# A decoder layer on eight cores: skip and residual written into open PSUM sums, fewer window copies, two weight loads moved in the queue

**Profiler page.** How to read it: one execution, slowest core, us unless ns; L and a number is a source line. 1 busy time by engine, 2 the same in 40 slices (tenths; PEclk the granted TensorE clock), 3 DMA queues, 4 the chain that set the end, 5 groups by cost and what they waited for, 6 DMA issues and landing times.

```text
span 87.4 us, 1516 instructions; the slowest of 8 cores (85.5 to 87.4 us)
## 1 busy us (share of the span) xinstructions
PE 75.8 (87%) x490; PEld 60.8 (70%) x490; DVE 58.3 (67%) x187; ACT 41.8 (48%) x105; POOL 41.0 (47%) x76
## 2 busy tenths in 40 slices
PE   4999897899989999999899499996799999999500
PEld 1384695578666697657753399995799999999400
DVE  3798648443986994399567436797657575775970
ACT  5380929800046986274081477743758436335000
POOL 5326882040463955023661999195398940000040
PEclk9999999759999999999999999999999999999985
DMA  0979607999994005600038029000000000000003
GB/s 11 148 250 322 217 9 238 192 276 315 307 324 164 0 0 130 234 0 0 8 48 304 8 37 295 28 0 0 0 8 4 0 0 0 8 0 0 0 0 120
DMA packets 3336, 8.74 MB, mean 100 GB/s; under 512 B 496, under 2 KB 1664, under 8 KB 3328
## 3 DMA queue, kind: packets, MB, share of 16 engines
q1 hardware_dynamic: 3328, 8.65, 33.5%
HBM read 8.36 MB, written 0.28 MB: 99 GB/s over the span
## 4 chain that ended last, share of the span: by engine, by line
PE 43%; DVE 28%; DMA 8%; ACT 8%; issue 6%; POOL 3%; POOLq 1%; SPq 0%; DVEq 0%
PE ps L1264 5%; PE ps L999 5%; PE ps L1265 5%; PE ps L1270 4%; DMA arev<-decay_rows 4%; DMA toep<-arev 4%; PE ps L992 3%; POOL rstd L353 3%; DVE cmat L765 3%; PE ps L994 3%; PE ps L993 3%; PE ps L1102 2%; ACT hh L568 2%; DVE hbuf L904 2%; PE ps L1008 2%
## 5 line engine op out<-in xcount | busy, mean ns | idle before, releaser
L393 POOL TENSOR_TENSOR wl<-raw,wh 128x512 fp32r<-128x512 f32 x21 | 26.9, 1303 | 12.4 <-ACT wh L452 12.4
L353 POOL TENSOR_TENSOR rstd<-rstd,minus_half 128x1 f32<-128x1 f32 x8 | 4.4, 553 | 23.5 <-DVE rstd L591 23.3
L1264 PE MATMUL ps<-xh,wh 128*128 128x256 f32 x56 | 13.9, 282 | 0.5 <-ACT xh L545 0.5
L1265 PE MATMUL ps<-xh,wl 128*128 128x256 f32 x56 | 13.8, 280 | 0.0
L999 PE MATMUL ps<-still 128*128 128x512 bf16 x37 | 11.4, 440 | 1.3 <-DVE still L598 1.3
L452 ACT ACTIVATE wh<-raw 128x512 fp32r<-128x512 f32 x21 | 12.0, 617 | 0.0
L568 ACT ACTIVATE hh<-hbuf 128x256 fp32r<-128x256 f32 x14 | 5.9, 418 | 11.8 <-DVE hbuf L904 11.8
L908 DVE TENSOR_TENSOR hl<-hbuf,hh 128x256 fp32r<-128x256 f32 x14 | 6.8, 488 | 6.8 <-ACT hh L568 6.8
L1264 PEld LDWEIGHTS ps<-xh,wh 128*128 128x128 f32 x56 | 10.5, 188 | 0.7 <-ACT xh L545 0.7
L1265 PEld LDWEIGHTS ps<-xh,wl 128*128 128x128 f32 x56 | 10.5, 188 | 0.0
L992 PE MATMUL ps<-wh,hh 128*128 128x256 f32 x28 | 8.1, 290 | 1.2 <-DVE hl L908 1.2
(11 more groups left out here) (206 smaller groups left out, 150.4 us busy)
## 6 DMA issues: line engine op xcount, KB each, us to landing
raw<-in_moe_w SPq DMA_DIRECT2D x7, 768.0 KB, 7.9
win<-in_win_t SPq DMA_DIRECT2D x1, 512.0 KB, 6.2
toep<-arev SPq DMA_DIRECT2D x2, 256.0 KB, 3.1
sw<-in_smallw SPq DMA_DIRECT2D x1, 334.0 KB, 6.6
row<-in_rows SPq DMA_DIRECT2D x1, 259.0 KB, 7.1
x_tm<-in_x SPq DMA_DIRECT2D x1, 256.0 KB, 2.9
cx_t<-in_ctx_t SPq DMA_DIRECT2D x1, 256.0 KB, 7.3
wout<-in_wout_t SPq DMA_DIRECT2D x1, 256.0 KB, 7.5
```

Of the source, the lines that this page charges most:

```text
L353: gp.tensor_tensor(rstd[:, t:t + 1], rstd[:, t:t + 1], minus_half[:], ALU.pow)\
L393: gp.tensor_tensor(wl[e][:, m], raw[:, e % RAW_SLOTS, m], wh[e][:, m].bitcast(F32), ALU.subtract).then_inc(s_wl, 1)
L1264: te.matmul(o, wh[e][:, m, c, fs], xh[:, c, :], start=m + c == 0, stop=False)
L1265: te.matmul(o, wl[e][:, m, c, fs], xh[:, c, :], start=False, stop=False)
```

**Timings so far.**

| what | value |
|---|---|
| median of 3 runs | 89.03 us (88.69 to 92.06) |
| the profiled execution's own time | 89.08 us |
| its span, core 6 (slowest) | 87.4 us |
| spans of cores 0 to 7 | 85.8, 86.7, 85.9, 86.6, 85.5, 86.0, 87.4, 87.1 us |
| TensorE busy, core 6 | 75.8 us (87%) |
| VectorE busy | 58.3 us (67%) |
| ScalarE busy | 41.8 us (48%) |
| GpSimd busy | 41.0 us (47%) |

**Computes.**

```python
xn = layernorm(x) * ln_g + ln_b
xz = xn @ W_in.T + b_in
x_proj, z = split(xz, 2);  z = silu(z)
B_proj = x_proj @ W_B.T * dt.mean()                 # 16 states
x_mean = causal depthwise conv of B_proj with the mean decay of each state
y = x_mean @ W_C.T + D_skip * x_proj
y = (y * z) @ W_out.T + b_out
x1 = layernorm(x + y + x)                           # the residual enters twice
```

**Modification.** The skip term is written by ScalarE into the two `MIX` banks, scaled by `D_skip`, and twice `x` plus `b_out` by VectorE into the two `OUT` banks. Both write over sums which TensorE has opened with matmuls of zeros (`still`), so the later matmuls add to them. `skip_diag` and the matmuls with it, and the residual matmuls, are gone. The z projection has two banks in place of one; its first half stands ahead of the convolution, its second half behind it. The `MIX` and `OUT` banks change places. The window copies are six on each engine, on 32 or 64 partitions, in place of eight. The loads of `wc` and `wout` move from before the decay store to behind the Toeplitz loads, ahead of the context tile's.

```diff
+BY_VECTOR = [(0, 2, 0), (0, 2, 2), (0, 1, 1), (1, 1, 1), (0, 1, 3), (1, 1, -1)]
+BY_SCALAR = [(2, 2, 0), (2, 2, -2), (3, 1, -1), (2, 1, -1), (3, 1, -3), (2, 1, 1)]
...
-    XT, XP, ZP, CONV, DECAY_SUM, GATES = (0, 1), (2, 3), 4, 5, 6, 7
-    SMALL, MIX, OUT = CONV, XT, XP
+    XT, XP, ZP, CONV, DECAY_SUM, GATES = (0, 1), (2, 3), (4, 7), 5, 6, 7
+    SMALL, MIX, OUT = CONV, XP, XT
...
-    def window(w, l):
-        n = T if w + l < LB else 1
+    def window(w, n, shift):
+        l = LB - 1 - w - shift
+        tiles = T if w + l < LB else 1
         first = LB + w + l
-        return (xwin[(LB - 1 - l) * BR:(LB - l) * BR, :, first:first + LB * (n - 1) + 1:LB, :],
-                ps[w * BR:(w + 1) * BR, SMALL, BP_COL:BP_COL + n * NS].rearrange("p (t g s) -> p g t s", t=n, g=SG),
-                dt_mean[w * BR:(w + 1) * BR, 0:1])
+        src, dst = slice(w * BR, (w + n) * BR), slice((w + shift) * BR, (w + shift + n) * BR)
+        return (xwin[dst, :, first:first + LB * (tiles - 1) + 1:LB, :],
+                ps[src, SMALL, BP_COL:BP_COL + tiles * NS].rearrange("p (t g s) -> p g t s", t=tiles, g=SG),
+                dt_mean[src, 0:1])
...
 # SyncE
             sp.dma_start(arev[S:].rearrange("(i j) s -> i (j s)", i=NS), zpad[:]).then_inc(s_pad, 16)
-            sp.dma_start(wc[:], wc_t).then_inc(s_wc, 16)
             sp.dma_start(row[:], rows.partition_broadcast(P)).then_inc(s_row, 16)
             sp.dma_start(cx_t[:], ctx_t.rearrange("(c p) n -> p c n", p=P)).then_inc(s_cxt, 16)
-            sp.dma_start(wout[:], wout_t).then_inc(s_wout, 16)
...
             for i in range(2):
                 sp.dma_start(toep[:, i], bass.AP(arev.tensor, (1 - i) * P * NS, [[NS, P], [NS, BR], [1, NS]]))\
                     .then_inc(s_toep[i], 16)
+            sp.dma_start(wc[:], wc_t).then_inc(s_wc, 16)
+            sp.dma_start(wout[:], wout_t).then_inc(s_wout, 16)
             sp.dma_start(ctb[:], ctx.rearrange("(t p) d -> p t d", p=P)).then_inc(s_ctb, 16)
...
 # ScalarE
-            for w in range(LB // 2, LB):
-                for l in range(LB):
-                    dst, src, step = window(w, l)
-                    sc.activation(dst, src, ACT.Identity, scale=step).then_inc(s_xwa, 1)
-            act.wait_ge(s_zp, KC)
+            for w, n, shift in BY_SCALAR:
+                dst, src, step = window(w, n, shift)
+                sc.activation(dst, src, ACT.Identity, scale=step).then_inc(s_xwa, 1)
+            act.wait_ge(s_begun, T + KC)
+            for c in range(KC):
+                sc.activation(ps[:, MIX[c], 0:S], xp_t[:, c, :], ACT.Identity, scale=col[:, C_DSKIP + c:C_DSKIP + c + 1])\
+                    .then_inc(s_skip, 1)
             for j in range(KC):
-                sc.activation(z_t[:, j, :], halves(ZP)[:, j, :], ACT.Silu,
+                act.wait_ge(s_zp, j + 1)
+                sc.activation(z_t[:, j, :], ps[:, ZP[j], 0:S], ACT.Silu,
                               bias=col[:, C_BIN + KC + j:C_BIN + KC + j + 1]).then_inc(s_zc, 1)
...
 # VectorE
-            for c in range(KC):
-                v.tensor_scalar(skip_diag[:, c, :], ident[:], col[:, C_DSKIP + c:C_DSKIP + c + 1], None, ALU.mult)\
-                    .then_inc(s_skip, 1)
...
-            for w in range(LB // 2):
-                for l in range(LB):
-                    dst, src, step = window(w, l)
-                    v.tensor_scalar(dst, src, step, None, ALU.mult).then_inc(s_xwv, 1)
+            for w, n, shift in BY_VECTOR:
+                dst, src, step = window(w, n, shift)
+                v.tensor_scalar(dst, src, step, None, ALU.mult).then_inc(s_xwv, 1)
             dve.wait_ge(s_row, 16)
-            v.scalar_tensor_tensor(x_tm[:], x_tm[:], 2.0, b_out_row.unsqueeze(1).broadcast_to([P, T, D]),
-                                   ALU.mult, ALU.add).then_inc(s_x2b, 1)
+            dve.wait_ge(s_begun, T)
+            for t in range(T):
+                v.scalar_tensor_tensor(ps[:, OUT[t], 0:D], x_tm[:, t], 2.0, b_out_row, ALU.mult, ALU.add).then_inc(s_x2b, 1)
...
 # TensorE
+            def begin(bank):
+                return te.matmul(ps[:, bank, 0:D], still[:, 0:P], still[:, 0:D], start=True, stop=False)
+            for t in range(T):
+                begin(OUT[t]).then_inc(s_begun, 1)
...
             project_b(0)
-            project_z(0, 0)
             pe.wait_ge(s_xpv, 1)
             project_b(1).then_inc(s_bp, 1)
-            project_z(0, 1)
             for c in range(KC):
-                project_z(1, c)
+                begin(MIX[c]).then_inc(s_begun, 1)
+            for c in range(KC):
+                project_z(0, c)
...
 # behind the convolution
-            pe.wait_ge(s_skip, KC)
             for c in range(KC):
-                te.matmul(ps[:, MIX[c], 0:S], skip_diag[:, c, :], xp_t[:, c, :], start=True, stop=False)
-            def residual(t):
-                pe.wait_ge(s_x2b, 1)
-                te.matmul(ps[:, OUT[t], 0:D], ident[:], x_tm[:, t, :], start=True, stop=False)
-            residual(0)
+                project_z(1, c)
             pe.wait_ge(s_wc, 16)
             pe.wait_ge(s_xe, 1)
+            pe.wait_ge(s_skip, KC)
             for c in range(KC):
                 te.matmul(ps[:, MIX[c], 0:S], wc[:, c * P:(c + 1) * P], xe[:].rearrange("p a r -> p (a r)"),
                           start=False, stop=True).then_inc(s_mix, 1)
-            residual(1)
             pe.wait_ge(s_wout, 16)
+            pe.wait_ge(s_x2b, T)
             for t in range(T):
                 for c in range(KC):
                     pe.wait_ge(s_y, c + 1)
...
+            pe.wait_ge(s_zc, KC)
             gate_inputs(1)
```

More of the change, by code:

```diff
@@ L140, in build @@
     z_t = mixer("z_t", [P, KC, S])
-    skip_diag = mixer("skip_diag", [P, KC, P])
     xwin = mixer("xwin", [P, SG, LB + NB, LB])
@@ L248, in build @@
     (s_zpad, s_half, s_ones, s_ident, s_masks, s_still, s_block, s_steps, s_inv, s_prio, s_hrow,
-     s_hones, s_cleared, s_vone, s_xwz, s_tri, s_all, s_future, s_ibf, s_hcol, s_nfloor, s_gbias, s_hwide, s_floor) = (
+     s_hones, s_cleared, s_vone, s_xwz, s_tri, s_future, s_ibf, s_hcol, s_nfloor, s_gbias, s_hwide, s_floor) = (
         sem(f"made_{n}") for n in ("zpad", "minus_half", "ones", "ident", "row_masks", "still",
                                    "block_mean", "power_steps", "inv_d", "prio", "head_rows", "head_ones",
-                                   "gates_and_rows_cleared", "value_ones", "windows_cleared", "to_here",
-                                   "all_before", "future", "ident_bf", "head_cols", "norm_floor",
+                                   "gates_and_rows_cleared", "value_ones", "windows_cleared", "triangles",
+                                   "future", "ident_bf", "head_cols", "norm_floor",
                                    "gate_biases", "head_wide", "floor_begun"))
-    (s_edt, s_ea, s_la, s_expo, s_pow, s_dsum, s_dblock, s_dpick, s_dmean, s_dtm, s_dtmc, s_skip, s_xt, s_xtv, s_xta,
+    (s_edt, s_ea, s_la, s_expo, s_pow, s_dsum, s_dblock, s_dpick, s_dmean, s_dtm, s_dtmc, s_skip, s_begun, s_xt, s_xtv, s_xta,
      s_xp, s_xpa, s_xpv, s_zp, s_zc, s_bp, s_xwv, s_xwa, s_conv, s_xsel, s_xm, s_xe, s_mix, s_y, s_o, s_x2b) = (
@@ L260, in build @@
                          "decay_blocks", "decay_picked", "decay_mean", "dt_mean_summed", "dt_mean_copied",
-                         "skip_diag_made", "x_turned", "x_scaled_by_vector", "x_scaled_by_scalar", "x_projected",
+                         "x_skipped", "sums_begun", "x_turned", "x_scaled_by_vector", "x_scaled_by_scalar", "x_projected",
                          "x_projected_by_scalar", "x_projected_by_vector", "z_projected", "z_gated", "bproj_summed",
@@ L371, in _ @@
             select(to_here[:], s_tri, 1, 0.0, ALU.is_ge, 0, [[1, P]], -1)
-            gp.memset(all_before[:], -1.0).then_inc(s_all, 1)
+            gp.memset(all_before[:], -1.0).then_inc(s_tri, 1)
             gp.memset(to_turn[:], 0.0).then_inc(s_cleared, 1)
@@ L647, in _ @@
                             ALU.mult, ALU.add).then_inc(s_xtv, 1)
-            dve.wait_ge(s_ident, 2)
-            for c in range(KC):
-                v.tensor_scalar(skip_diag[:, c, :], ident[:], col[:, C_DSKIP + c:C_DSKIP + c + 1], None, ALU.mult)\
-                    .then_inc(s_skip, 1)
             v.tensor_reduce(state_mask[:], ident[:].rearrange("p (m s) -> p s m", s=LB), X, ALU.add)\
@@ L1045, in _ @@
                 last.then_inc(s_xp, 1)
+            def begin(bank):
+                return te.matmul(ps[:, bank, 0:D], still[:, 0:P], still[:, 0:D], start=True, stop=False)
+            for t in range(T):
+                begin(OUT[t]).then_inc(s_begun, 1)
             def project_z(j, c):
-                last_ = project(halves(ZP)[:, j, :], KC + j, c)
+                last_ = project(ps[:, ZP[j], 0:S], KC + j, c)
                 if c == KC - 1:
@@ L1087, in _ @@
             gate_inputs(0)
-            pe.wait_ge(s_xwv, LB * LB // 2)
-            pe.wait_ge(s_xwa, LB * LB // 2)
```

(5 more changed lines are left out.)

**Estimate beforehand.** The prediction took VectorE's wait for the context tile on the slowest core, core 7, as the bound: a span of 87.1 to 87.4 us plus about 1.6 us between span and time, given as 88.6 us, range 87.1 to 89.9.

**Effect.** New time over old: 1.024, so slower.

The changed kernel takes 91.4 us (median of 5, 91.05 to 94.12) against 89.15 us before (median of 5, 88.69 to 92.39): ratio 1.024, 95% interval 1.018 to 1.029. It is slower, by 1.8% at the least, and outside the range. The execution whose profile is shown took 93.58 us, more than the median, so its rows show where time goes, and the size of the change is taken from the ratios.

What follows compares the result with a forecast made beforehand.

Steps and rivals of the forecast that it cites:

- The time is set by the slowest core, and there by VectorE's wait for the context tile: First stage, core 7: VectorE idles 1.51 us until the context tile lands; claimed as the wall for all cores once TensorE is freed.
- Core 6 drops to some 86 us and core 7 stays at 87.1 to 87.4: Forecast core spans: core 6 gains about 1.5 to 2 us in the first stage; core 7 is held by the context tile.
- 1.6: Time in us, about, that the forecast added between the slowest core's span and the kernel's time.
- The store of the decay means lands 0.9 to 1.2 us earlier: First stage's decay store, 3.51 us on core 6: expected earlier because the wc and wout loads leave the queue ahead of it.
- The context tile lands 0 to 0.3 us later: Context load, now behind wc and wout (384 KB, 1.2 us at 332 GB/s), with the store landing 0.9 to 1.2 us earlier.
- A core ends 65.5 us behind the start of the statistics: From the start of the second stage's layer norm statistics to the end: cores 6 and 7 both took 65.5 to 65.6 us.
- The strongest way to a slower kernel: Rival: decay store has fixed latency, lands no earlier; context tile comes 1.2 us later, giving 90.1 us; chance of slower 0.09.

**Why the prediction was wrong.**

The prediction said 88.6 us (no difference within 2%) and the kernel took 91.4, by the ratio 2.4% more than before.

**The main cause.** TensorE waits for VectorE's gating ahead of the mixer's output projection, and VectorE waits for the context tile. The change takes the skip and residual matmuls out of this stretch and lets the tile come later. TensorE then sits idle, on the slowest core for 3.26 us where it had been 0.17, and its granted clock falls to 0.50 (1.2 in place of 2.4 GHz), there from 23 to 33 us. That the lost clock costs the time was shown with eight matmuls of zeros put into that wait and nothing else altered: the kernel then took 1.000 (0.990 to 1.010) of the time before in one run and 1.001 (0.994 to 1.009) in another, where the change without them took 1.024 (1.018 to 1.029) and 1.022 (1.011 to 1.033). With and without were run on different chips, each beside the kernel before. Two cores, one in each kernel, with nearly the same start of the layer norm's statistics (22.53 and 22.65 us) end at 91.9 us without these matmuls and at 88.1 with them; the difference seen in the 3.8 us between is the clock, 0.50 up to 33 us in the one and 1.00 in the other. The 3.8 us are of one core in an execution of 93.58 us and not the size of the effect on the median. The Trainium skill says, in "TensorE: Matmul & The Clock Gate", section "HAM oscillation — how this bites in real kernels", that a wait for a DMA between bursts of matmuls makes the clock gate throttle again, so that the next burst starts cold. The traces agree in part: in two executions of the changed kernel seven cores fell to half clock between 14 and 36 us, six of them behind a wait of 1.84 to 3.26 us ahead of the output projection, while a core with a wait of 2.35 us kept its clock.

**Point by point.**

- *The time is set by the slowest core, and there by VectorE's wait for the context tile.* Right as to the wait, but not as to all that it costs, as said below. With VectorE's sum over this tile moved behind the gating the kernel took 89.03 us, 0.988 (0.977 to 0.998) of the kernel before, and TensorE's wait was 0.25 us on the core that had waited 3.26.
- *Core 6 drops to some 86 us and core 7 stays at 87.1 to 87.4.* The other way about: core 6 took 87.4 and core 7 86.2, and the slowest were cores 5 (91.9) and 1 (90.5). Even as worked out, 87.1 to 87.4 and 1.6 are 88.7 to 89.0 and not 88.6.
- *The store of the decay means lands 0.9 to 1.2 us earlier.* About right. On core 6 it was issued at 9.43 and landed at 10.85 us, against 8.76 and 12.27. On the other seven cores the load that follows it was issued 1.4 to 1.5 us behind the store in place of 2.0 to 2.7, a gain of 0.6 to 1.2 us.
- *The context tile lands 0 to 0.3 us later: `wc` and `wout`, 384 KB ahead of it, cost 1.2 us at 332 GB/s, and the earlier store gives most of it back.* Missed in size. On the slowest core the tile came at 20.02 in place of 17.98 us, and the core moved 228 GB/s from 13 to 15 us and 240 from 15 to 18 where the sum used 332; at 240, 384 KB are 1.6 us. The load was issued no earlier either (12.70 against 12.54 us), since the issues of the two loads, 0.43 us each, stand in front of it.
- *Does the late tile alone decide the time?* Not as far as the runs show. With only the loads moved the kernel took 0.996 (0.988 to 1.005) of the time before, and the change with the loads put back still took 1.027 (1.013 to 1.041, from a single execution). With matmuls of zeros in the wait, loads moved and loads put back gave 1.001 (0.994 to 1.009) and 1.000 (0.982 to 1.018), with slowest cores of 87.7 and 87.9 us. The statistics do begin later in the middle of the cores, by 0.7 us with only the loads moved and by 0.9 us with the matmuls of zeros. An estimate for core 5, the slowest, without any loss of clock: 22.53, the 65.5 us behind it and 1.6 us give 89.6 us, still inside the range.
- *A core ends 65.5 us behind the start of the statistics.* **This step failed.** It holds at full clock only: the slowest core took 69.4 us, 3.9 more. The prediction put the cost of TensorE's new idle time at nothing. The profile before had already shown such a fall, on the very core whose chain the prediction read. It gave the skip matmuls 1.93 us there; most of this time ran at half clock, and at full clock the same four took 1.13. Kernel before, core 6, timeline and windows (last three columns: clock, DMA share, GB/s):

```profile
16.36 2.00 PE L1102 MATMUL ps<-xp_t,skip_diag 128*128 128x256 f32 x4
```

```profile
16.00:17.00 1.00, 1.00 (x10) 0.71 (x11) 0.47 (x2) 1.00 (x1) 0.00 (x0) 0.74 1.11 150
17.00:18.00 1.00, 1.00 (x4) 0.82 (x3) 0.92 (x3) 0.11 (x1) 0.00 (x0) 0.50 0.80 212
18.00:19.00 1.00, 1.00 (x3) 0.74 (x3) 0.48 (x2) 0.00 (x0) 0.40 (x1) 0.50 1.03 276
```

and core 5 of the same execution, at clock 1.00:

```profile
16.30 1.13 PE L1102 MATMUL ps<-xp_t,skip_diag 128*128 128x256 f32 x4
```

- *The strongest way to a slower kernel is a store of fixed latency, 90.1 us.* Neither the way nor the time: the store did get faster, and the clock was not on the list of rivals.

**What stays open.** Which wait makes a core fall is not settled by these runs: one of 1.84 us did, one of 2.35 (core 6 of the changed kernel) and one of 2.08 (the kernel before with only the loads moved) did not; two cores fell behind a wait of 0.91 us for the second Toeplitz load, and core 6 of the kernel before behind waits of 0.63 and 0.20 us there. So falls are not new with the change, and the kernel before has them too. How much of the 2.2% the longer wait for the tile adds to the missing matmuls cannot be told either: the changed kernel with and without the loads moved has 1.022 and 1.027, with intervals that overlap and the second from a single execution. The tile adds 2.04 and the earlier end of the work ahead 1.05 of the 3.09 us on the slowest core of one execution; yet the loads alone, moved in the kernel before, cost nothing measurable. The skip and residual matmuls were never put back alone: that they, and not the new order of the z projection or the fewer window copies, had filled the wait is read from the timelines and not shown by a run. The executions behind the ratios of the changed kernel (90.98 to 91.40 us) were not profiled; the two that were took 93.58 and 93.06 us, and one of these had a second slow core, 90.5 us, whose mixer was late as a whole. Lower clocks behind 48 us occur in the kernel before too, and were not studied.

**What to carry to other kernels.**

Work of TensorE that stands in a wait may be what holds its clock: before it is taken out, look for the wait that then lies bare, and count that the next stage may run at half clock for several microseconds. Where an engine's queue waits for a load that the next step doesn't need, move that step ahead of it first; here two instructions moved by a few lines took the changed kernel from 1.022 to 0.988 of the time before. On several cores, work out the step for the core that is worst off, not for the typical one.

**What the runs showed of the hardware that was not expected.**

- At half clock TensorE stayed there while it was fully busy: 9 us of 9 busy at clock 0.50 from 23 to 32 us, on the slowest core of the changed kernel. A second execution had the same from 23 to 30 us. Other cores came back after some 3 us. Two cores fell behind a wait of no more than 0.91 us.
- The store of 16 KB to DRAM took 3.51 us on core 6 behind a full queue (332 GB/s from 8 to 10 us) and 1.42 us in the changed kernel, where 208 GB/s were moved. With only the loads moved the load that follows it was issued 1.4 to 1.5 us behind it on all eight cores.
- The same load of the context tile, in one execution of the changed kernel, let VectorE start its sum at 16.96 us on core 0, at 20.02 on core 5 and at 22.48 on core 1 (issued at 12.16, 12.70 and 14.40), so a wait for it has to be planned for the worst of eight cores.
